# Reordering the first image's prologue in a group-norm attention block

## The diff under test

The query/key weights and the norm vectors are loaded from ScalarE's DMA queue instead of SyncE's; a small exponential loads ScalarE's table early; TensorE runs the fold of mixw before the group mean and variance instead of around the variance. The high half of image 0 is computed straight from x (scale = gain, bias = gain_b - mu * gain, four small VectorE instructions), while VectorE centres into another buffer for the low half. The first two mix products run interleaved over the channel tiles, and two of the four value quarters of image 0 run right behind them, into other banks, so that blocks 2 and 3 have no product. One half of image 1's statistics moves from the prologue into block 0, and its mean, variance, centring and high halves each one block later (norm_step of image 0 from 0 to 1; high halves from blocks 2 and 3 to 3 and 4).

```diff
@@ -197,13 +202,15 @@
                 product = [*second_half, None, None, *values][i]
                 return [product] if product else []
             next_first_half = [("mix", b + 1, t, 0) for t in range(CT)]
+            if b == 0:
+                values[0:2] = [None, None]
             product = [*second_half, *values, *next_first_half][i]
+            found = [product] if product else []
             if i == norm_step(b):
-                return [("mean", b + 1), product]
+                return [("mean", b + 1), *found]
             if i == norm_step(b) + 1:
-
-                return [product, ("var", b + 1)] if b == 0 else [("var", b + 1), product]
-            return [product]
+                return [("var", b + 1), *found]
+            return found
 
         def ends_image(g, steps):
 
...
@@ -217,11 +224,14 @@
         def norm_step(b):
 
 
-            return MEAN_STEP if b else 0
-
-        PROLOGUE = [("mix", 0, t, 0) for t in range(CT)]
-        order = PROLOGUE + [task for g in range(BLOCKS) for task in tasks_of(g)]
-        place = {task: k for k, task in enumerate(order)}
+            return MEAN_STEP if b else MEAN_STEP - 1
+
+        FIRST_MIX = [("mix", 0, t, 0) for t in range(CT)]
+        FIRST_VALUES = [("val", 0, quarter) for quarter in range(2)]
+        later = [task for g in range(BLOCKS) for task in tasks_of(g)]
+        order = FIRST_MIX + FIRST_VALUES + later
+        banked = FIRST_MIX + later
+        place = {task: k for k, task in enumerate(banked)}
         products = [task for task in order if task[0] in ("mix", "val")]
         count = {task: k + 1 for k, task in enumerate(products)}
 
...
@@ -235,6 +245,8 @@
             return (mu_ready, task[1] + 1) if task[0] == "mean" else (var_ready, task[1] + 1)
 
         def bank_of(task):
+            if task in FIRST_VALUES:
+                return ps_out[:, task[2]]
             return ps_task[:, place[task] % 2]
 
         def task_target(task, mix, val):
...
@@ -276,8 +288,6 @@
                 for half in range(HALVES):
                     sp.dma_start(x_sb[:, t, half * BANK:(half + 1) * BANK], x_tile[0, t, half]
                                  ).then_inc(first_loaded[t][half], DMA_INC)
-            sp.dma_start(qkv_rows[:, 0:2 * CT], qkv_v[:, 0:2 * CT]).then_inc(qk_loaded, DMA_INC)
-            sp.dma_start(norm_vectors[:].rearrange("p k t -> p (k t)"), norms).then_inc(vectors_loaded, DMA_INC)
             sp.dma_start(projT, projT_w.rearrange("(t p) c -> p t c", p=P)).then_inc(proj_loaded, DMA_INC)
             sp.dma_start(qkv_rows[:, 2 * CT:], qkv_v[:, 2 * CT:]).then_inc(v_loaded, DMA_INC)
             sp.dma_start(x_of(1), x_image[1]).then_inc(x_loaded[1], DMA_INC)
...
@@ -363,19 +373,27 @@
                 act.wait_ge(*pair_moves(g))
                 nc.scalar.copy(turned(pT_hi, g), arrived(g)).then_inc(pT_hi_ready, 1)
 
+            def first_high(half):
+
+                cols = slice(half * BANK, (half + 1) * BANK)
+                for t in range(CT):
+                    act.wait_ge(shift_ready, t + 1)
+                    nc.scalar.activation(h_hi[:, 0, t, cols], x_sb[:, t, cols], ACT.Identity,
+                                         bias=shift[:, t:t + 1], scale=gain[:, t:t + 1]
+                                         ).then_inc(h_hi_ready if half else first_hi_ready, 1)
+
+            act.dma_start(qkv_rows[:, 0:2 * CT], qkv_v[:, 0:2 * CT]).then_inc(qk_loaded, DMA_INC)
+            act.dma_start(norm_vectors[:].rearrange("p k t -> p (k t)"), norms).then_inc(vectors_loaded, DMA_INC)
+            act.wait_ge(half_ready, 1)
+            nc.scalar.activation(table_warm[:], minus_half[:], ACT.Exp).then_inc(table_loaded, 1)
             act.wait_ge(mixw_done, 1)
             nc.scalar.mul(mixw_hi[:], ps_fold[:, 0], SCALE).then_inc(fold_hi, 1)
-            act.wait_ge(vectors_loaded, DMA_INC)
-            for half in range(HALVES):
-                cols = slice(half * BANK, (half + 1) * BANK)
-                for t in range(CT):
-                    act.wait_ge(centred if half else first_centred, t + 1)
-                    nc.scalar.activation(h_hi[:, 0, t, cols], x_sb[:, t, cols], ACT.Identity,
-                                         bias=gain_b[:, t:t + 1]).then_inc(h_hi_ready if half else first_hi_ready, 1)
-            for task in PROLOGUE:
-                task_high(task)
+            first_high(0)
             act.wait_ge(valw_done, 1)
             nc.scalar.copy(valw_hi[:], ps_fold[:, 1]).then_inc(fold_hi, 1)
+            first_high(1)
+            for task in FIRST_MIX + FIRST_VALUES:
+                task_high(task)
 
             for g in range(STEPS):
                 b, i = divmod(g, KB)
...
@@ -467,11 +485,32 @@
                 nc.vector.tensor_scalar(x_of(c)[:, t, cols], x_of(c)[:, t, cols], mu[:, t:t + 1],
                                         gain[:, t:t + 1], ALU.subtract, ALU.mult).then_inc(ready, 1)
 
-            def norm_low(c, t, cols=slice(0, N), high=h_hi_ready, ready=h_ready):
-                dve.wait_ge(high, CT * c + t + 1)
-                nc.vector.scalar_tensor_tensor(h_lo[:, c % 2, t, cols], x_of(c)[:, t, cols], gain_b[:, t:t + 1],
-                                               h_hi[:, c % 2, t, cols].bitcast(F32), ALU.add,
-                                               ALU.subtract).then_inc(ready, 1)
+            def norm_low(c, t):
+                dve.wait_ge(h_hi_ready, CT * c + t + 1)
+                nc.vector.scalar_tensor_tensor(h_lo[:, c % 2, t], x_of(c)[:, t], gain_b[:, t:t + 1],
+                                               h_hi[:, c % 2, t].bitcast(F32), ALU.add,
+                                               ALU.subtract).then_inc(h_ready, 1)
+
+            def first_shift(t):
+                dve.wait_ge(mu_ready, 1)
+                dve.wait_ge(gain_ready, 1)
+                nc.vector.tensor_scalar(shift[:, t:t + 1], mu[:, t:t + 1], gain[:, t:t + 1], -1.0,
+                                        ALU.mult, ALU.mult).then_inc(offset_ready, 1)
+                dve.wait_ge(offset_ready, t + 1)
+                nc.vector.tensor_tensor(shift[:, t:t + 1], shift[:, t:t + 1], gain_b[:, t:t + 1],
+                                        ALU.add).then_inc(shift_ready, 1)
+
+            def first_low(t, half):
+
+                cols = slice(half * BANK, (half + 1) * BANK)
+                done = centred if half else first_centred
+                nc.vector.tensor_scalar(probs[:, t, cols], x_sb[:, t, cols], mu[:, t:t + 1],
+                                        gain[:, t:t + 1], ALU.subtract, ALU.mult).then_inc(done, 1)
+                dve.wait_ge(done, t + 1)
+                dve.wait_ge(h_hi_ready if half else first_hi_ready, t + 1)
+                nc.vector.scalar_tensor_tensor(h_lo[:, 0, t, cols], probs[:, t, cols], gain_b[:, t:t + 1],
+                                               h_hi[:, 0, t, cols].bitcast(F32), ALU.add,
+                                               ALU.subtract).then_inc(h_ready if half else first_ready, 1)
 
             def task_low(task):
                 dve.wait_ge(task_hi, count[task])
...
@@ -534,26 +573,22 @@
                 channel_stats(0, t)
             group_stats(0, ps_out[:, 0, 0:CT])
             group_var(0, ps_out[:, 1, 0:CT])
-            group_scale(0)
-            for t in range(CT):
-                centre(0, t, slice(0, BANK), first_centred)
             dve.wait_ge(fold_hi, 1)
             nc.vector.scalar_tensor_tensor(mixw_lo[:], ps_fold[:, 0], SCALE, mixw_hi[:].bitcast(F32),
                                            ALU.mult, ALU.subtract).then_inc(fold_lo, 1)
+            group_scale(0)
             for t in range(CT):
-                norm_low(0, t, slice(0, BANK), first_hi_ready, first_ready)
+                first_shift(t)
             for t in range(CT):
-                centre(0, t, slice(BANK, N), centred)
-            if 0 not in POOL_NORMS:
-                for t in range(CT):
-                    norm_low(0, t, slice(BANK, N))
-            for task in PROLOGUE:
-                task_low(task)
-            for t in range(CT):
-                channel_stats(1, t)
+                first_low(t, 0)
             dve.wait_ge(fold_hi, 2)
             nc.vector.tensor_tensor(valw_lo[:], ps_fold[:, 1], valw_hi[:].bitcast(F32),
                                     ALU.subtract).then_inc(fold_lo, 1)
+            for t in range(CT):
+                first_low(t, 1)
+            for task in FIRST_MIX + FIRST_VALUES:
+                task_low(task)
+            channel_stats(1, 0)
 
             for g in range(STEPS):
                 b, i = divmod(g, KB)
...
@@ -577,7 +612,7 @@
                 if 0 <= g - LOW_LAG < BLOCKS:
                     split_low(g - LOW_LAG)
                 if b + 1 < B:
-                    if b > 0 and 0 <= i - norm_step(b) + 2 < CT:
+                    if 0 <= i - norm_step(b) + 2 < CT:
                         channel_stats(b + 1, i - norm_step(b) + 2)
```

(37 more changed lines are left out.)

## What the kernel has to compute

```python
h = group_norm(x, norm_w, norm_b)              # x: 32 x 256 x 32 x 32 f32, 8 groups, N = 1024 pixels
q, k, v = split(einsum('oc,bchw->bohw', qkv_w, h))
attn = softmax(einsum('bnc,bcm->bnm', q, k) * 256 ** -0.5)
out = einsum('bnm,bmc->bnc', attn, v)
return x + einsum('oc,bchw->bohw', proj_w, out) + proj_b
```

## Where the time went without the edit

| what | value |
|---|---|
| time, median of 3 runs | 254.33 us (254.24 to 255.18) |
| profiled execution, span of the slowest core | 252.4 us (cores 249.7 to 252.4) |
| busy: TensorE, VectorE, ScalarE, GpSimd | 94%, 69%, 52%, 5% of the span |
| TensorE busy in 5 to 10 us, 10 to 15, 15 to 20, 20 to 25, 25 to 30 | 1.24, 4.74, 3.60, 3.80, 4.39 us |
| granted TensorE clock in the same stretches | 0.90, 0.50, 0.92, 1.00, 1.00 |
| TensorE busy in 26.6 to 58 us, 58 to 63, 63 to 100, 100 to 245 | 31.3 of 31.4, 3.76, 37.00, 144.71 us |
| first bytes of x issued, last statistics of x begin | 1.07, 9.05 us |
| folds begin on TensorE (mixw, valw) | 10.82, 14.79 us |
| first mix product, first scores | 18.59, 22.82 us |

### Its profile

How to read it: one execution, slowest core, us unless ns; L and a number is a source line. 1 busy time by engine, 2 the same in 40 slices (tenths; PEclk the granted TensorE clock), 3 DMA queues, 4 the chain that set the end, 5 groups by cost and what they waited for, 6 DMA issues and landing times.

```text
span 252.4 us, 3483 instructions; the slowest of 8 cores (249.7 to 252.4 us)
## 1 busy us (share of the span) xinstructions
PE 236.9 (94%) x1108; PEld 195.1 (77%) x1108; DVE 174.9 (69%) x249; ACT 131.2 (52%) x173; POOL 11.7 (5%) x13
## 2 busy tenths in 40 slices
PE   6378999998999999999999999999999999999992
PEld 6356788875888888888888888888888888888781
DVE  2448688899887675968787875969556855587302
ACT  0044458888657446565556536664555645562100
POOL 0010013720000100000000100000000000000000
PEclk9779999999999999999999999999999999999999
DMA  5910006488472409871574318361674267448553
GB/s 131 296 72 1 0 3 149 78 226 214 63 190 47 122 1 207 229 177 54 114 207 74 108 15 221 99 138 31 134 198 81 90 143 186 91 120 206 86 115 134
DMA packets 16785, 30.63 MB, mean 121 GB/s; under 512 B 1664, under 2 KB 3712, under 8 KB 16768
## 3 DMA queue, kind: packets, MB, share of 16 engines
q1 hardware_dynamic: 16768, 30.42, 50.5%
HBM read 9.44 MB, written 4.19 MB: 54 GB/s over the span
## 4 chain that ended last, share of the span: by engine, by line
PE 69%; DMA 11%; DVE 6%; issue 5%; ACT 3%; SPq 3%; DVEq 1%; ACTq 0%
PE ps_scores L597 10%; PE ps_scores L599 10%; PE ps_scores L598 9%; PE ps_out L597 9%; PE ps_out L599 8%; PE ps_out L598 8%; DMA y<-x 6%; PE ps_task L597 5%; PE ps_task L598 4%; PE ps_task L599 4%; DMA x_sb<-x 3%; DMA moved<-flipped 2%; SPq L310 2%; PE ps_scores L696 2%; ACT probs L392 1%
## 5 line engine op out<-in xcount | busy, mean ns | idle before, releaser
L489 DVE TENSOR_REDUCE neg_max<-ps_scores 128x1 f32<-128x1024 f32 x32 | 39.1, 1221 | 33.2 <-PE ps_scores L599 33.2
L392 ACT ACTIVATE probs<-ps_scores,neg_max 128x1024 f32<-128x1024 f32 x32 | 35.7, 1115 | 50.1 <-DVE neg_max L489 50.0
L597 PE MATMUL ps_scores<-h_hi,mix_hi 128*128 128x512 f32 x128 | 50.3, 393 | 2.4 <-DVE mix_lo L478 2.3
L399 ACT ACTIVATE probs<-probs,row_inv 128x1024 f32<-128x1024 f32 x32 | 36.9, 1154 | 25.8 <-DVE row_inv L494 25.8
L599 PE MATMUL ps_scores<-h_hi,mix_lo 128*128 128x512 f32 x128 | 50.2, 393 | 0.0
L598 PE MATMUL ps_scores<-h_lo,mix_hi 128*128 128x512 f32 x128 | 50.1, 392 | 0.0
L597 PE MATMUL ps_out<-pT_hi,val_hi 128*128 128x512 f32 x112 | 44.5, 398 | 0.3 <-DVE pT_lo L484 0.3
L599 PE MATMUL ps_out<-pT_hi,val_lo 128*128 128x512 f32 x112 | 44.1, 394 | 0.0
L598 PE MATMUL ps_out<-pT_lo,val_hi 128*128 128x512 f32 x112 | 44.0, 393 | 0.0
L484 DVE TENSOR_TENSOR pT_lo<-moved,pT_hi 128x1024 fp32r<-128x1024 f32 x32 | 38.1, 1195 | 3.2 <-ACT pT_hi L364 3.2
L512 DVE STREAM_TRANSPOSE flipped<-probs 128x1024 f32<-128x1024 f32 x32 | 39.5, 1234 | 0.8 <-ACT probs L399 0.8
(11 more groups left out here) (68 smaller groups left out, 253.6 us busy)
## 6 DMA issues: line engine op xcount, KB each, us to landing
moved<-flipped SPq DMA_DIRECT2D x60, 256.0 KB, 4.6
y<-x SPq DMA_DIRECT2D x8, 512.0 KB, 7.7
out<-y SPq DMA_DIRECT2D x7, 512.0 KB, 5.8
x_sb<-x SPq DMA_DIRECT2D x2, 1024.0 KB, 7.2
x_sb<-x SPq DMA_DIRECT2D x4, 256.0 KB, 5.0
y<-x SPq DMA_DIRECT2D x1, 1024.0 KB, 10.1
moved<-flipped SPq DMA_DIRECT2D x8, 128.0 KB, 3.0
flipped<-qkv_w SPq DMA_DIRECT2D x1, 512.0 KB, 7.8
```

The source lines that it names most:

```text
L392: nc.scalar.activation(probs[:, s].rearrange("p (d j a) -> p d j a", d=QUARTERS, a=Q), by_quarter, ACT.Exp, bias=neg_max[:, s:s + 1], accu ...
L399: nc.scalar.mul(probs[:, s], probs[:, s], row_inv[:, s:s + 1]).then_inc(scaled, 1)
L489: nc.vector.tensor_reduce(neg_max[:, g % 2:g % 2 + 1], ps_scores[:, g % 2], AX_X, ALU.max, negate=True).then_inc(max_ready, 1)
L597: nc.tensor.matmul(dst, w_hi, m_hi, start=start, stop=False)
```

## On the chip

The edit cost 2.6% of the run time.

The changed kernel takes 261.15 us (median of 4 runs, 260.27 to 261.97) against 254.51 us (4 runs of the kernel before). The ratio is 1.0259, 95% interval 1.0227 to 1.0290: slower by 6.6 us. The sign is the one forecast, the size six times that, and the time lies outside the range.

The account below looks back on a forecast made before the run. TensorE, 94% busy, bounds the kernel. Third maximum at 33.4 us, plus 21.3 us and about 5.6 us, puts image 1's scores at about 60.3 us, 1.1 us later: 254.3 + 1.1 = 255.4 us, range 253.0 to 257.0 us.

Parts of the forecast that it names:

- The sign: Whole kernel: slower, 255.4 us against 254.3 us; chances 0.40 slower by over 0.5%, 0.41 within 0.5%, 0.19 faster.
- the later normalisation of image 1: Image 1's high halves on ScalarE stand behind pT_hi copies, the second behind that at 50.02 us instead of 46.37 us.
- a rival: Blocks 2 and 3 of image 0, without their product, starve TensorE; filled again, 254 to 256 us; no chance given.
- The block phase starts 2.1 us earlier: Image 0's third block: VectorE's third maximum comes at about 33.4 us instead of 35.48 us, 2.1 us won.
- the prologue gains: Prologue: fold no longer waits behind x loads; first scores about 0.8 us earlier than 22.82 us.
- The gain of image 0: Prologue: fold first may hold the group mean back, so gain comes about 0.5 us later than 13.44 us.
- GpSimd ends 21.3 us after the third maximum: Image 1's low half: second high half ends 16.7 us after the maximum, GpSimd takes about 4.6 us, ending at 54.7 us.
- The chain: ScalarE and DMA: first pT_hi copy waits for the shuffle until 9.9 us after the third maximum, high halves behind copies.
- 5.6 us to image 1's scores: After GpSimd's end: one mix, one score block and one mix, about 5.6 us; image 1's scores start at about 60.3 us.
- The strongest way to the other side: Prologue wins over 3 us and the shuffle lands sooner; GpSimd ends near 52 us, time about 252.8 us.

## Looking back

### Why the prediction was right in sign and wrong in size

**The main cause is the later normalisation of image 1, as the prediction said.** In block order, its mean, variance, centring and high halves were moved one block down, so that the high halves stand on ScalarE behind copies that wait for the shuffle DMA. GpSimd then finishes image 1's low half at 58.6 us instead of 51.8 us (medians of the cores), and TensorE waits 4.5 us for it on the profiled core, 4.3 to 5.9 us over the cores. Put alone into the kernel before, this move cost 4.6 us (254.97 to 259.58 us, ratio 1.0183); taken out of the changed kernel, it brought the time from 261.15 to 257.54 us. No run moved the high halves alone; that it is their place behind the copies is read from the trace, where their input was ready at 42.57 us and they ran at 46.55 and 51.14 us. The second cause is the weights' load beside x (1.5 us alone); both moves put into the kernel before gave 261.71 us, as much as the whole change. That the emptied blocks are to blame was a rival; with the value quarters put back in them the changed kernel took 262.48 us, no less.

The prediction's sum was: block phase 2.1 us earlier (the third maximum, VectorE's in the third block of image 0, at 33.4 us), GpSimd's end 21.3 us after it, 5.6 us from there to image 1's scores, which gave 60.3 us; they came at 66.2 us. Term by term, on the profiled core:

- **"The block phase starts 2.1 us earlier" was 0.0 us (missed by 2.1 us; by the medians of the cores it started 1.1 us later).** This step failed by its premise, and with it the claim that the prologue gains. The gain of image 0 was to come 0.5 us later, because the fold on TensorE may hold the mean back. It came 2.0 us later (15.44 instead of 13.44 us), because x itself came late: its last statistics were aggregated at 12.30 us instead of 9.85 us, and a 256 KB load of x took 8.5 us to land instead of 5.0 us. The 512 KB of weights now travelled beside x, not behind it. The prediction saw that the fold no longer waits and left out who pays. With only this load put on the other queue the kernel before took 256.10 us, 1.5 us more than 254.60 us. The Trainium skill, DMA: Bandwidth & Descriptors, section "Issuing engines are not separate DMA queues", states that loads issued by different engines run on the same 16 DMA engines and interleave. The trace agrees: 8.5 us instead of 5.0 us for each load of x. The removal of image 1's statistics from the path did bring about what was expected: the scores started 1.1 us late (23.91 for 22.82 us), the third maximum was level. With the later normalisation put alone into the kernel before, the distance from the first scores to the third maximum shrank alike, from 12.7 to 11.6 us.
- **"GpSimd ends 21.3 us after the third maximum" was 22.2 us (57.69 - 35.45), missed by 0.9 us.** The chain was right: the first copy behind the shuffle DMA began 10.15 us after the maximum (9.9 forecast), then came each copy and a high half behind it. Only GpSimd was under-sized. Its second addition took 2.76 us instead of 1.89 us, because it now ran beside a subtraction of VectorE (last section).
- **"5.6 us to image 1's scores" was 8.4 us (missed by 2.8 us).** It was the right number at a full clock. The prediction itself had TensorE idle for 7 us (it was 6.3 to 7.9 us over the cores), and did not ask what the clock does then: it put the clock's cost at nothing. The clock fell to half: 0.50 from 58 to 62 us, matmuls 0.43 us apart instead of 0.23 us. With the waits filled by dummy matmuls the stretch took 5.6 us on every core (median 7.7 us without them), the clock stood at 1.00, and the time was 259.09 us, 2.1 us less.

2.1 + 0.9 + 2.8 make 5.8 us, nearly the whole distance between 60.3 and 66.2 us, and also between 255.4 and 261.15 us. The split leans on the core: the profiled one has the earliest third maximum of the eight (35.45 us, median 36.3) and the longest stretch to image 1's scores (8.4 us, median 7.7). By the medians the misses are 2.9, 0.9 and 2.1 us, together 5.9 us, and the late prologue is the largest.

The strongest way to the other side, a prologue that wins over 3 us and a shuffle that lands sooner, had neither: the prologue won nothing, and the first copy behind the shuffle began 10.15 us after the third maximum (9.93 us before).

One thing stays open. With the normalisation put back early, the changed kernel is still 1.16% slower than before (0.56% to 1.76%), while the weights' queue alone costs 0.62% (0.37% to 0.87%). TensorE idled 4.0 to 4.7 us between 27 and 62 us there, on the profiled core 1.8 us of it for image 1's statistics and 1.6 us for exponentials. The 1.8 us have a visible source: VectorE wrote the low halves of the two early value quarters first, so that image 1's statistics began at 27.38 us, 1.6 us after the first scores, and not 0.4 us after them as before (23.19 and 22.82 us). That the blocks without a product lose again what the two early value quarters won is likely from these waits, but no run isolates it; the intervals overlap too.

### What to carry to other kernels

Work taken out of a block shortens only the engine it ran on. Before moving a piece of an in-order schedule one step down, follow it through every engine that it passes and every wait that it then stands behind; here the emptied blocks were longer for ScalarE and the DMA than for TensorE. Price an idle stretch of TensorE twice, once for the wait and once for the matmuls behind it at half clock (2.1 us here), and when a load is moved to a second queue, name the load that shares the DMA engines with it: here that was x, on the critical path, with 8.5 us from issue to landing instead of 5.0 us.

### What the runs showed of the hardware that was not expected

- The clock was lost after short idle stretches, and not on every core alike. On the profiled core of the changed kernel TensorE idled 2.0 us up to 48.93 us, and matmuls stood 0.43 us apart from about 50.2 us on. The same wait was 1.8 to 2.1 us on all cores; three (idle 2.0, 2.1 and 1.9 us) show a granted clock of 0.57 to 0.59 from 50 to 54 us, the other five (1.8 to 2.0 us) 1.00, and those fell to 0.74 to 0.84 between 54 and 58 us, in the longer wait. From 58 to 62 us all eight stood at 0.50.
- An addition of 128x1024 on GpSimd took 1.89 us or 2.76 us in the same kernel, by what VectorE did beside it. The slow one began at 52.44 us, while VectorE ran this subtraction (its timeline in the changed kernel):

```profile
52.26 1.18 DVE L523 TENSOR_TENSOR pT_lo<-moved,pT_hi 128x1024 fp32r<-128x1024 f32 x1
```

  The subtraction ended 1.00 us after the addition began, and the addition took 0.87 us more. In the traces of all eight kernels, 8 cores each, this addition appears 128 times. It took 1.89 to 1.91 us with at most 0.16 us of such an overlap, 2.35 to 2.36 us with 0.59 us, 2.75 to 2.76 us with 1.0 us and 2.87 to 2.89 us with 1.1 us: 1.89 us plus the overlap less 0.13 us, within 0.02 us each time. A subtraction with one input in PSUM (val_lo, 0.36 us of overlap) ran beside additions of 1.89 us, too. The other way round VectorE paid: when GpSimd's subtraction ran on for 0.35 us beside the next such subtraction of VectorE (57.34 us), that one took 1.43 us instead of 1.18 to 1.23 us. The Trainium skill, SBUF — State Buffer, section "SBUF: two separate sides", states that a GpSimd operation that reads SBUF and a VectorE operation with two SBUF inputs take one shared port pair in turns, the later one blocked until the other ends. These numbers agree with it; no run changed the overlap alone.
